# A transformer and graph layer over eight batches: the first two pipeline steps rearranged in copies, order and tiling

### What is the reference?

```python
def adaln(x, cond, W, b):
    scale, shift = split(cond @ W.T + b, 2)
    return layernorm(x) * (1 + scale[:, None, :]) + shift[:, None, :]

# layer 0
n = adaln(x, cond, w_adaln1, b_adaln1)
q, k, v = (n @ w.T + b, reshaped to (8, 256, 16, 16), for (wq, bq), (wk, bk), (wv, bv))
s = einsum('blhd,bmhd->bhlm', q, k) / 4
s = where(key_padding_mask[:, None, None, :], -inf, s)
x = x + einsum('bhlm,bmhd->blhd', softmax(s), v).reshape(8, 256, 256) @ wo.T + bo
n = adaln(x, cond, w_adaln2, b_adaln2)
x = x + gelu(n @ w1.T + b1) @ w2.T + b2              # 1024 hidden features

# layer 1
q_exp = where(x.sum(-1) == 0, 0, cond[:, None, :])
sf = concatenate([x, q_exp], -1) @ W_self.T + b_self
out = sf
for d in range(2):                                   # adj, and adj transposed
    A = adj_d[:, :, :20, :]                          # 11 labels
    aff = (sf @ Wq[d].T + bq[d]) . (sf[:, :20] @ Wk[d].T + bk[d]) / 4, by head
    w = softmax(where(A.sum(-1) > 0, aff, -9e15) + A @ w_bias + b_bias)
    out = out + Wout[d] applied by head to (w @ sf[:, :20]) + bout[d]
return x + relu(out)
```

### Which lines change?

In the first two steps alone, unless said otherwise: the third row set of QS and the third of KS are issued by ScalarE's queue, and the row sets stand at offsets 0, 5 and 4 (in all steps). The mask row is made before KS is filled. Of the graph weights, gw, four fifths are loaded behind the stacks. x is transposed ahead of the conditions, with small products before, between and after. The rounded normed input is written straight from PSUM. Heads 8 to 11 have a transfer of maxima of their own. w2 is rounded after the last exponential, and its remainder is taken on GpSimd. The output projection goes by token tile into two banks, the keys' remainder comes behind the layer norm, and 14 filler products stand where 29 stood.

```diff
-SLOT_ROW = (0, 4, 1)
+SLOT_ROW = (0, 5, 4)
...
+EARLY_MAX_HEADS = (8, 12)
+EARLY = 4
...
+        def token_tile(t_all, t):
+            return t_all[:, :, t * P:(t + 1) * P]
+        def tile_bank(bank):
+            return bank[:, 0:ND * P].rearrange("p (k q) -> p k q", k=ND)
+        def max_heads(b, g):
+            return (12, 16) if b is None and g == 2 else MAX_HEADS[g]
+        def max_slot(b, g):
+            return 1 if b is None and g == 2 else g % 2
...
-                    sp.dma_start(gw[:], gat_w[:, :, 3 * D:8 * D]).then_inc(w_gat, 16)
-                    sp.wait_ge(setup_pool, 5)
+                    sp.dma_start(gw[:, :, 0:D], gat_w[:, :, 3 * D:4 * D]).then_inc(w_gat, 16)
+                    sp.wait_ge(mask_ready, 1)
...
-                        if part == r:
+                        if part == r and not (b is None and r == 0 and at > 0):
...
-                        sp.wait_ge(setup_pool, 4)
+                        sp.wait_ge(setup_pool, 2)
...
+                    if b is None:
+                        sp.wait_ge(setup_pool, 4)
...
+                        sp.dma_start(gw[:, :, D:], gat_w[:, :, 4 * D:8 * D]).then_inc(w_gat2, 16)
...
+                        if b is None and g == 2:
+                            sp.wait_ge(one_mx_mid, 1)
+                            first, end = EARLY_MAX_HEADS
+                            for r in range(2):
+                                sp.dma_start(QS[ROW_MAX + r:ROW_MAX + r + 1, first:end, :].bitcast(F32),
+                                             mxp[0:end - first, 0, r].bitcast(F32)).then_inc(one_stack, 16)
...
+                pool.wait_ge(w_mask, 32)
+                nc.gpsimd.tensor_scalar(mrow[:], mrow_u8[:], MASKED, None, ALU.mult).then_inc(mask_ready, 1)
...
+                def w2_low_part(i):
+                    part = slice(i * NM // 2, (i + 1) * NM // 2)
+                    nc.gpsimd.tensor_tensor(w2[1][:, part], w2_f32[:, part], w2[0][:, part], ALU.subtract
+                                            ).then_inc(w2_low, 1)
+                if a is not None and b is None:
+                    pool.wait_ge(w_hi, 6)
+                    w2_low_part(0)
...
+                if a is not None and b is None:
+                    pool.wait_ge(ln2, 5 * (a + 1))
+                    w2_low_part(1)
...
+                    def affine(dst, k):
+                        return nc.scalar.activation(dst[:, k], bk[5][:, k * L:(k + 1) * L], ACT.Identity,
+                                                    bias=ada[:, 0, 2 + k, bass.ds(h, 1)],
+                                                    scale=ada[:, 0, k, bass.ds(h, 1)])
+                    if a is None:
+                        affine(nT[0], 0)
+                        affine(nT[0], 1).then_inc(nT_hi, 1)
                     for k in range(ND):
-                        nc.scalar.activation(nT_f32[:, k], bk[5][:, k * L:(k + 1) * L], ACT.Identity,
-                                             bias=ada[:, 0, 2 + k, bass.ds(h, 1)],
-                                             scale=ada[:, 0, k, bass.ds(h, 1)]).then_inc(nT_done, 1)
-                    act.wait_ge(nT_done, ND * (h + 1))
-                    nc.scalar.activation(nT[0], nT_f32, ACT.Copy).then_inc(nT_hi, 1)
+                        affine(nT_f32, k).then_inc(nT_done, 1)
+                    if a is not None:
+                        act.wait_ge(nT_done, ND * (h + 1))
+                        nc.scalar.activation(nT[0], nT_f32, ACT.Copy).then_inc(nT_hi, 1)
...
+                def second_slot(dst, at, parts, ready, sent):
+                    act.wait_ge(hi_done, ready)
+                    nc.scalar.dma_start(dst[SLOT_ROW[at]:P:STEP].bitcast(F32), parts[:, 0].bitcast(F32)
+                                        ).then_inc(sent, 16)
...
+                    if b is None:
+                        act.wait_ge(w_gsq, 16)
+                        weight_parts(gsq_f32, gsq[0])
...
+                    if a is not None and b is None and n == 2:
+                        act.wait_ge(one_mxT, 1)
+                        act.wait_ge(m_stack[0], 32)
+                        nc.scalar.activation(mxp[0:EARLY, 0, 0], bk[7][0:EARLY, 0:L], ACT.Copy).then_inc(one_mx_hi, 1)
...
-                    if a is not None and b is None and n == 7:
+                    if h is not None and a is None and n == 7:
+                        act.wait_ge(setup_pool, 2)
+                        act.wait_ge(zeros_done, 1)
+                        second_slot(QS, 2, qp, ND, q_stack)
+                    if a is not None and b is None and n == NH - 1:
...
+                if a is not None and b is None:
+                    for t in range(NT):
+                        act.wait_ge(one_attnT[t], 1)
+                        nc.scalar.activation(token_tile(attnT[0], t), tile_bank(bk[2 + t]),
+                                             ACT.Copy).then_inc(one_attnT_hi[t], 1)
...
+                if h is not None and a is None:
+                    act.wait_ge(setup_pool, 4)
+                    second_slot(KS, 1, kp, 2 * ND, k_stack)
...
-                    for k in range(ND):
-                        nc.scalar.activation(nT2_f32[:, k], bk[2][:, k * L:(k + 1) * L], ACT.Identity,
-                                             bias=ada[:, 1, 2 + k, bass.ds(a, 1)],
-                                             scale=ada[:, 1, k, bass.ds(a, 1)]).then_inc(nT2_done, 1)
+                    for dst, done in (((nT2[0], nT2_hi),) if b is None else ()) + ((nT2_f32, nT2_done),):
+                        for k in range(ND):
+                            nc.scalar.activation(dst[:, k], bk[2][:, k * L:(k + 1) * L], ACT.Identity,
+                                                 bias=ada[:, 1, 2 + k, bass.ds(a, 1)],
+                                                 scale=ada[:, 1, k, bass.ds(a, 1)]).then_inc(done, 1)
...
+                if a is not None and b is None:
+                    dve.wait_ge(one_mx_hi, 1)
+                    nc.vector.tensor_tensor(mxp[0:EARLY, 0, 1], bk[7][0:EARLY, 0:L], mxp[0:EARLY, 0, 0],
+                                            ALU.subtract).then_inc(one_mx_mid, 1)
...
-                    weight_parts(6, w2_f32, w2)
...
+                if a is not None and b is None:
+                    for t in range(NT):
+                        dve.wait_ge(one_attnT_hi[t], 1)
+                        nc.vector.tensor_tensor(token_tile(attnT[1], t), tile_bank(bk[2 + t]),
+                                                token_tile(attnT[0], t), ALU.subtract).then_inc(one_attnT_lo[t], 1)
...
-                rest(1, kp, C_BK)
-                if a is not None:
+                if not (a is not None and b is None):
+                    rest(1, kp, C_BK)
...
+            def warm_up(n):
+                for _ in range(n):
+                    mm(bk[0][:, 0:P], ident, ident, start=True, stop=True)
+            pe.wait_ge(w_col, 16)
+            warm_up(15)
+            pe.wait_ge(ln1, 5)
+            transpose_tokens(bk[5], xt).then_inc(xnT_psum, 1)
+            warm_up(3)
             pe.wait_ge(w_cond, 16)
-            pe.wait_ge(w_col, 16)
             conditions(0)
+            warm_up(9)
...
-                    if j == 2 and h is not None:
+                    if j == 2 and h is not None and a is not None:
                         pe.wait_ge(ln1, 5 * (h + 1))
                         transpose_tokens(bk[5], xt).then_inc(xnT_psum, 1)
-                        if a is None:
-                            pe.wait_ge(w_hi, 1)
-                            keep_warm(10, bk[0])
...
+                if a is not None and b is None:
+                    first, end = EARLY_MAX_HEADS
+                    pe.wait_ge(max_done, NH * a + end)
+                    pe.wait_ge(mx_mid, 1)
+                    for t in range(NT):
+                        last = nc.tensor.transpose(bk[7][0:end - first, t * P:(t + 1) * P], mx[:, t, first:end], ident)
+                    last.then_inc(one_mxT, 1)
...
+                def output_product(t, passes):
+                    for n in passes:
+                        i, j = PASSES[n]
+                        for k in range(ND):
+                            last = mm(bk[6 + t][:, 0:D], attnT[j][:, k, t * P:(t + 1) * P], wo[i][:, k, 0:D],
+                                      start=(n == 0 and k == 0), stop=(n == 2 and k == ND - 1))
+                    return last
...
+                if a is not None and b is None:
                     project(bk[0][:, 0:L], wk, nT, 0)
-                if a is not None:
-                    pe.wait_ge(attn_done, NT * (a + 1))
-                    transpose_tokens(bk[2], attn).then_inc(attnT_psum, 1)
-                graph_scores(3)
-                if h is not None:
+                    for t in range(NT):
+                        pe.wait_ge(attn_done, NT * a + t + 1)
+                        for k in range(ND):
+                            last = nc.tensor.transpose(bk[2 + t][:, k * P:(k + 1) * P],
```

(126 more changed lines are left out.)

### Where does the old version spend its time?

The page is one execution under the profiler, slowest core; times in us unless marked ns, Lnnn a source line. Parts: engine busy times, 40 slices in busy tenths (PEclk is TensorE's granted clock), DMA queues, the critical chain, the costliest instruction groups (busy, mean ns, idle before and its releaser), DMA issues.

```text
span 450.4 us, 10447 instructions
## 1 busy us (share of the span) xinstructions
PE 416.5 (92%) x3684; PEld 371.5 (82%) x3684; DVE 349.9 (78%) x775; ACT 243.1 (54%) x475; POOL 167.5 (37%) x180
## 2 busy tenths in 40 slices
PE   3969999999999999999999999999999999989995
PEld 3856799879896898779897998789887998679884
DVE  1577568968988789868988789868997799868564
ACT  6336536564736564656636564656646472647223
POOL 7710116042633245043623255043704252334524
PEclk9959999999999999999999999999999999999999
DMA  7980620045001520053001610052001600110000
GB/s 259 328 242 3 170 74 1 1 120 126 25 3 49 129 67 24 1 149 91 23 1 48 166 50 1 16 154 71 23 1 53 164 23 4 26 54 23 1 2 23
DMA packets 19705, 31.46 MB, mean 70 GB/s; under 512 B 2256, under 2 KB 12000, under 8 KB 19424
## 3 DMA queue, kind: packets, MB, share of 16 engines
q1 hardware_dynamic: 19680, 31.13, 24.0%
HBM read 16.16 MB, written 2.11 MB: 41 GB/s over the span
## 4 chain that ended last, share of the span: by engine, by line
issue 37%; PE 27%; POOL 17%; DVE 11%; DMA 4%; ACT 2%; POOLq 1%; SPq 1%; DVEq 0%
PE bk L1003 6%; POOL hT_lo_part L431 4%; POOL s L471 3%; PE bk L1028 3%; PE bk L1118 3%; PE bk L1080 3%; PE bk L1012 2%; PE bk L1152 2%; PE bk L1053 2%; DMA KS<-mask_scratch 2%; DVE mx L742 2%; POOL acc L460 1%; POOL x L440 1%; PE bk L994 1%; POOL x L464 1%
## 5 line engine op out<-in xcount | busy, mean ns | idle before, releaser
L742 DVE TENSOR_REDUCE mx<-bk 128x2 f32<-128x512 f32 x128 | 84.1, 684 | 8.2 <-PE bk L1053 7.8
L1053 PE MATMUL bk<-KS,QS 126*128 126x256 f32 x256 | 54.0, 299 | 5.0 <-DVE mx L742 4.1
L1080 PE MATMUL bk<-QS,KS 128*128 128x256 f32 x256 | 53.7, 302 | 0.3
L451 POOL TENSOR_TENSOR adj_i<-adj_i,edge 128x880 f32<-128x880 f32 x8 | 15.3, 1919 | 100.8 <-DVE cnt L768 100.8
L611 ACT ACTIVATE cw_f<-bk 128x512 f32<-128x512 f32 x64 | 36.3, 595 | 26.4 <-PE bk L1080 25.5
L1053 PEld LDWEIGHTS bk<-KS,QS 126*128 126x128 f32 x256 | 39.4, 194 | 9.8 <-DVE mx L742 8.1
L471 POOL TENSOR_TENSOR s<-s,mx 128x320 f32<-128x320 f32 x32 | 23.3, 729 | 60.7 <-DVE mx L893 60.7
L1080 PEld LDWEIGHTS bk<-QS,KS 128*128 128x128 f32 x256 | 37.7, 188 | 9.8 <-issue 5.7
L611 ACT ACTIVATE PT_late<-bk 128x512 f32<-128x512 f32 x64 | 36.3, 596 | 7.1 <-PE bk L1080 6.1
L431 POOL TENSOR_TENSOR hT_lo_part<-hT_lo_part_f,cw 128x512 fp32r<-128x512 f32 x24 | 32.0, 1334 | 17.4 <-DVE cw L793 17.2
L514 ACT ACTIVATE hT_lo_part_f<-bk,col 128x256 f32<-128x256 f32 x64 | 26.8, 472 | 16.4 <-PE bk L1003 15.8
(11 more groups left out here) (153 smaller groups left out, 1122.0 us busy)
## 6 DMA issues: line engine op xcount, KB each, us to landing
QS<-qp SPq DMA_DIRECT2D x24, 256.0 KB, 4.3
KS<-kp SPq DMA_DIRECT2D x24, 256.0 KB, 3.6
adj_i<-in_adj SPq DMA_DIRECT2D x8, 440.0 KB, 3.3
xt<-in_x SPq DMA_DIRECT2D x8, 256.0 KB, 3.2
x<-in_x SPq DMA_DIRECT2D x8, 256.0 KB, 2.7
out<-acc SPq DMA_DIRECT2D x8, 256.0 KB, 2.2
ow_lo_f<-in_ow_w SPq DMA_DIRECT2D x1, 1280.0 KB, 10.7
gw<-in_gat_w SPq DMA_DIRECT2D x1, 1280.0 KB, 14.2
```

The source lines that it names most:

```text
L742: nc.vector.tensor_reduce(mx[:, t, n:n + 2], S_BK[j % 2][:].rearrange("p (h q) -> p h q", h=2), AX_X, ALU.max).then_inc(max_done, 1)
L1053: last = mm(S_BK[j % 2][:, i * L:(i + 1) * L], QS[0:SCORE_K, n + i, t * P:(t + 1) * P], KS[0:SCORE_K, n + i, :], start=True, stop=True)
L1080: last = mm(ST_BK[n % 2][:, t * L:(t + 1) * L], KS[:, n, t * P:(t + 1) * P], QS[:, n, :], start=True, stop=True)
```

### How long did it take before?

| | before |
|---|---|
| median of 3 runs | 451.78 us |
| the profiled execution | 452.2 us, span 450.4 us |
| PE / PEld busy | 416.5 us (92%) / 371.5 us (82%) |
| DVE busy | 349.9 us (78%) |
| ACT busy | 243.1 us (54%) |
| POOL busy | 167.5 us (37%) |
| stage 0 to 21 us: PE busy, DMA | 13.47 us, 299 GB/s |
| stage 21 to 29 us: PE busy, DMA | 3.46 us, 272 GB/s |
| stage 29 to 72 us (three windows): PE busy | 12.24 + 9.67 + 19.30 us |
| stage 72 to 112 us: PE busy | 39.27 us |

### Faster or slower?

Run time went down by 1.1%.

The changed kernel takes 447.43 us, the median of 4 runs (447.17 to 447.79), against 452.16 us of the kernel before in 4 runs (450.59 to 452.99). The ratio is 0.9893, with a 95% interval of 0.9864 to 0.9922. The profiled execution has a span of 445.5 us where it was 450.4.

What follows compares the result with a forecast made beforehand. It took TensorE, busy 92% of the span, with a chain of waits in the first 66 us; 3.3, 1.3 and 1.3 us sum to 5.9, less a little for collisions, giving 446.3 us, range 443.0 to 449.8.

Steps and rivals of the forecast that it cites:

- its largest term: Before batch 0's first scores: 1.0 MB of graph weights behind the stacks, two copy queues and an earlier start; 3.3 us.
- what lies ahead of the stacks: Queue before the stack copies: 1.0 MB of graph weights moved behind them, about 2.5 to 4 us less in front.
- The second queue: Stack copies before the first scores: spread over two queues, counted within the 3.3 us, no size of its own.
- The earlier start: Projections of batch 0: start about 1 us earlier, x transposed before the conditions, separate rounding copy of 0.63 us gone.
- The zeros of KS: Filling of KS before the K copies: come later, since the mask row goes first, and eat some of the gain.
- the other side: Slower case, chance 0.05: postponed 1.0 MB delays first maxima, late zeros hold K copies, some 4 us each; about 454 us.
- Heads 8 to 11: Their maxima and exponentials in the first steps: own, earlier transfer and moved rounding of w2 give about 1.3 us.
- The output product: Output projection to second layer norm: token tiles about 0.6 us, 15 fewer fillers 1.8 us, half given back; 1.3 us together.
- collisions: Maxima's transfers against the weights now queued later: a little taken off the 5.9 us sum.

### Why was the prediction right, and which steps of it missed?

It said 446.3 us in a range of 443.0 to 449.8, and the kernel takes 447.43. The direction and the size were right, and so was the mechanism of its largest term. The terms of its sum missed by 0.7 to 0.9 us each, partly against one another, and the loop gave 0.74 us that it did not have. That the total came within about 1.1 us of the measured time is therefore in part luck.

**The main cause: what lies ahead of the stacks.** About half of the gain of 4.7 us, 2.4 us, comes from loading 1 MB of the graph weights, gw, behind the copies that the first scores wait for, and not ahead of them. The first scores wait for the copies of queries and keys and for the mask row behind them. The prediction said that 1.0 MB of graph weights behind the stacks, copies on two queues and an earlier start would bring the first scores 3.3 us earlier. They came 2.5 us earlier (28.72 to 26.20 us), although the first copy did not. The part of gw was shown by putting all of it back in front, with all the rest of the change kept: the kernel took 449.83 us instead of 447.43, and the stretch from the first copy to the first scores was 11.56 us, against 11.48 before the change and 8.91 after it. From 16 to 18 us, when the first copy is issued, the DMA share is 0.99 in the kernel before and 1.00 with gw in front (415 and 411 GB/s), and 0.26 in the changed kernel (88 GB/s): the copies no longer stand behind weights. While they run, from 20 to 26 us, the DMA share is at 0.98 or more in all three, with 231 to 284 GB/s in the changed kernel (weights issued from 22.8 us on are mixed in): the copies are bound by the rate of transfer. 1 MB at 250 GB/s is some 4 us, at the 350 to 441 GB/s of the weights that follow some 2.4 to 3, and the 2.65 us between the two kernels (11.56 - 8.91, one trace each) is nearer to the weights' own rate.

**The second queue** was part of the same term. With the copies all on one queue the kernel took 447.96 us, which can't be told from 447.43; the traces show 0.67 us for it, and two traces of the same code (the kernel before, and the kernel before with its last fillers cut) differ by 0.76 us in this stretch, so that a gain is not shown. The Trainium skill, page DMA: Bandwidth & Descriptors, section Issuing engines are not separate DMA queues, says that copies begun on several engines share the same 16 DMA engines and save only the time of issuing. The traces agree: the mask row was issued 1.36 us sooner behind the first copy (3.11 against 4.47 us), and the first scores started 0.67 us sooner behind it.

**The earlier start failed.** The prediction said that projections would start about 1 us earlier, as x is transposed first. The first copy of QS was issued at 17.29 us, against 17.24. x was ready for its transposes at 7.0 us (6.26 + 0.73), but the first 15 warm-up products held TensorE until 8.8: their 30 passes took 6.03 us, 0.20 us each, where the 18 passes behind the conditions took 2.25 us, 0.125 each. The row of the granted clock does not tell the two apart; it reads 1.00 in both. So TensorE came late, and with the transposes in front the conditions began at 9.76 instead of 7.43 us. So the normed input began to be written at 12.40 us instead of 11.99, and without the separate rounding its rounded part was ready at 13.4 us instead of 13.7. The projections still began later, at 14.22 us instead of 13.89, because VectorE, which also starts behind the conditions, had the last remainder of the weights ready at 14.1 us instead of 13.5. Faster products then made up for it: from 15.45 us on their pairs start 0.24 us apart, where in the kernel before the first five started 0.43 us apart. A shorter warm-up was not tried. The zeros of KS, which the prediction feared on the other side, ended at 16.85 us instead of 14.19, still ahead of the first K copy at 18.95 us, and took nothing.

**Heads 8 to 11 were oversized.** The prediction's step that failed here took two rows of the trace, the third transfer of maxima (1.94 us) and the rounding of w2 (1.90 us), as waits. It gave 1.3 us to their own transfer of maxima and the moved rounding of w2; the stretch that holds them, from the first shifted scores to the first normalised heads, is 0.41 us shorter (16.70 us), and in one variant that has both changes, the keys' and values' products put back, it was 17.10 us against 17.11 before. The kernel before had these lines:

```profile
45.14 0.98 PE L1028 MATMUL bk<-qkvw_hi 128*128 128x256 f32 x6
...
46.26 0.30 PEld L1080 LDWEIGHTS bk<-QS,KS 128*128 128x128 f32 x2 [0.35 <-DMA QS<-mxp]
46.27 0.51 PE L1080 MATMUL bk<-QS,KS 128*128 128x256 f32 x2
...
46.81 2.28 ACT L611 ACTIVATE cw_f<-bk 128x512 f32<-128x512 f32 x4 [0.20 <-PE bk L1080]
```

Six filler products stood in the place of the wait, from 45.14 to 46.12 us, and TensorE's weight loads waited only 0.35 us after theirs. The rounding on ScalarE ended at 46.60 us, and the exponential that follows began at 46.81, when it had the scores that TensorE began at 46.27: it waited for them and hardly for the rounding. A transfer's 1.94 us in the chain of waits was not 1.94 us of wait. Both halves were only read from the traces and not undone by themselves.

**The output product was undersized, and for another reason than was said.** The prediction counted 0.6 us for tiles and 0.7 for 15 of 29 fillers; the stretch gave 1.99 us. Cutting the fillers in the kernel before, with nothing else changed, gave nothing in time (452.27 us against 452.00) and 0.33 us in the trace: TensorE idled 1.31 us in their place. Putting the 12 products of keys and values ahead of the output product again, with all the rest kept, cost 1.1 us (448.57 us) and 0.97 us in the trace. The stretch ends with the layer norm, which starts when the output product ends; the order of the products is half of the gain. The other 0.69 us (1.99 - 0.97 - 0.33, an estimate, as the three were not measured in one kernel) are left for the tiles and VectorE's later remainder of the keys together, which were not taken apart.

**The clock ate part of the gain.** The prediction had only "collisions" of the maxima's transfers with the later weights for losses, and the first of these transfers took 1.76 us in the chain of waits, against 1.74 before. But between the first scores and the first shifted scores the changed kernel is 0.59 us slower. The query stacks land earlier against the mask row, so the 9 fillers end at 24.1 us and TensorE, which had idled 1.0 us just before them, idles 2.1 us; the granted clock goes from 1.00 to 0.50 (2.4 to 1.2 GHz) and comes back only at about 31.8 us, 5.6 us after the first scores. With 25 fillers in place of 9 the clock stays at 1.00, this stretch takes 7.84 us instead of 9.02, and the kernel 446.56 us. The kernel before was at 0.50 here too, from 24 us at the latest to about 32.7, 4.0 us after its first scores, so the change made the cold work 1.6 us longer. At 1.18 us for 5.6 us that is an estimate of 0.3 us of the 0.59; traces of the same code differ by 0.26 us in this stretch (8.43 us in the kernel before, 8.69 us with its last fillers cut), and the rest is not taken apart. The Trainium skill, page TensorE: Matmul & The Clock Gate, section HAM oscillation — how this bites in real kernels, describes how waits for DMA let the clock fall, so that the work behind them starts cold; this trace agrees, with 2.1 us of waiting and 5.6 us at half clock.

**The loop.** The changed kernel and the five kernels that differ from it in one point, the one with the old row offsets (295.83 us) among them, take 295.70 to 295.86 us from the first to the seventh store; the kernel before and the one with only its fillers cut take 296.60 and 296.56. So the 0.74 us belong to the change, and not to the offsets. They sit in one wait: VectorE is idle before it forms sf, the input of the graph layer, for 0.78, 0.55, 0.54, 0.53 and 0.53 us in the five passes of the kernel before, and for 0.43 us in each pass of the changed kernel, a difference of 0.78 us in all. Why the wait is shorter stays open.

### What carries over to other kernels?

When a small transfer gates the first real work, count the bytes that are queued ahead of it, and move behind it whatever nobody waits for yet; that was worth 2.4 us here, and a second issuing queue next to nothing. Fillers in the chain of waits may only stand where a wait would be: ask what the work behind them waits for (here a layer norm), and pull forward the product that starts that. When a wait is moved or split, look at the granted clock behind it, and let the filler last until what it bridges has landed.

### What did the runs show of the hardware?

- Waits of 1.0 and 2.1 us, with 1.3 us of fillers between them, left TensorE at half clock for the next 5.6 us of nearly unbroken work (26.2 to 31.8 us), and that made a stretch of 7.84 us one of 9.02 us.
- The copies from SBUF to SBUF alone (20 to 22 us of the changed kernel) ran at 231 GB/s with the DMA engines full (share 1.07), where the weights from HBM reached 350 to 441 GB/s (28 to 32 us).
- The first 30 passes of the warm-up took 0.20 us each and the 18 after the conditions 0.125 us each, both with a granted clock of 1.00 in the trace's rows.
- Nothing in the diff touches VectorE's wait before sf in the loop, and it differs in every one of five passes (0.78 and then 0.53 to 0.55 us, against 0.43 us).
